# Values and keys of a half batch ahead of the next half's transposes and latent product

**Trace summary.** One profiled execution on the slowest core, in us unless ns is written; L12 is line 12 of the kernel. 1 busy time (PEld: TensorE's weight loads), 2 busy tenths in 40 slices (PEclk: granted clock), 3 DMA queues, 4 the chain that ended last, 5 costly groups with the idle time before them and its releaser, 6 DMA issues. The chain is left out here.

```text
span 1223.9 us, 22784 instructions
## 1 busy us (share of the span) xinstructions
PE 1067.1 (87%) x8587; PEld 485.5 (40%) x8588; DVE 946.9 (77%) x1457; ACT 780.4 (64%) x1552; POOL 318.6 (26%) x462
## 2 busy tenths in 40 slices
PE   6887489927777999999999999999999998887897
PEld 4676267714341222222222222222222257466654
DVE  7977533428779999999999999999999537844445
ACT  4543123314440799999999999999999956722321
POOL 4631346565741000000000000000000043065263
PEclk9977699958985899999999999999999997988999
DMA  8111023025996022102212011222010003213522
GB/s 295 71 32 39 26 53 62 27 80 85 174 239 119 2 34 33 26 11 33 33 34 33 18 19 33 34 33 33 12 25 2 3 2 130 66 43 84 82 61 80
DMA packets 88355, 70.38 MB, mean 58 GB/s; under 512 B 42132, under 2 KB 72084, under 8 KB 87480
## 3 DMA queue, kind: packets, MB, share of 16 engines
q1 hardware_dynamic: 83384, 58.96, 21.1%
q0 software_dynamic: 4864, 9.97, 4.6%
HBM read 41.44 MB, written 27.39 MB: 56 GB/s over the span
## 5 line engine op out<-in xcount | busy, mean ns | idle before, releaser
L1383 DVE TENSOR_REDUCE mx<-p_psA 128x1 f32<-128x1024 f32 x512 | 585.5, 1217 | 9.4 <-PE p_psA L1542 9.4
L1474 ACT ACTIVATE p_pt<-p_psS 128x512 f32<-128x512 f32 x1024 | 548.2, 596 | 38.1 <-PE p_psS L1564 18.5
L1577 PE MATMUL p_acc<-p_pt,V 128*32 128x256 f32 x4096 | 328.5, 392 | 15.4 <-ACT attn L1465 13.8
L1542 PE MATMUL p_psA<-K,Q 48*128 48x512 bf16 x1024 | 320.1, 395 | 9.4 <-DVE mx L1383 7.8
L1564 PE MATMUL p_psS<-Q,K 51*128 51x512 bf16 x1024 | 310.3, 384 | 0.0
L1577 PEld LDWEIGHTS p_acc<-p_pt,V 128*32 128x32 f32 x4096 | 81.9, 108 | 211.4 <-ACT p_pt L1474 110.5
L1300 POOL TENSOR_TENSOR mr<-zeros,mx 128x16 f32<-128x16 f32 x32 | 7.1, 223 | 547.1 <-DVE mx L1383 547.1
L1542 PEld LDWEIGHTS p_psA<-K,Q 48*128 48x128 bf16 x1024 | 57.1, 95 | 232.8 <-DVE mx L1383 196.2
L1564 PEld LDWEIGHTS p_psS<-Q,K 51*128 51x128 bf16 x1024 | 62.6, 93 | 18.1 <-ACT p_pt L1474 12.6
L957 ACT ACTIVATE f_h1T<-f_mod_ps 128x512 f32<-128x512 f32 x40 | 23.9, 597 | 64.4 <-PE f_mod_ps L1057 49.2
L996 DVE TENSOR_TENSOR f_h<-f_bank,b 128x512 f32<-128x512 f32 x40 | 27.7, 692 | 33.3 <-PE f_bank L1049 29.9
(11 more groups left out here) (317 smaller groups left out, 1448.4 us busy)
## 6 DMA issues: line engine op xcount, KB each, us to landing
Q<-q_rows SPq DMA_DIRECT2D x32, 192.0 KB
K<-k_rows SPq DMA_DIRECT2D x32, 192.0 KB
w<-in_w SPq DMA_DIRECT2D x2, 2048.0 KB
hrows<-h SPq DMA_DIRECT2D x8, 512.0 KB, 3.2
result<-f_shared_kept SPq DMA_DIRECT2D x12, 256.0 KB
result<-f_y SPq DMA_DIRECT2D x10, 256.0 KB
V<-v_rows SPq DMA_DIRECT2D x16, 144.0 KB
x<-in_x SPq DMA_DIRECT2D x4, 512.0 KB, 5.5
```

The costliest lines, as they stand in the source:

```text
L1383: dve.tensor_reduce(mx[v % 2][:, h, qt:qt + 1], psA[t][:], AX.X, ALU.max).then_inc(a_max, 1)
L1474: act.activation(pt[s % 2][:, head_at(s, j), :], psS[k % 3][:], ACT.Exp, scale=INV_SCALE).then_inc(s_out, 1)
L1542: mm = pe.matmul(psA[t][:, c * 512:(c + 1) * 512], Q[g % NBUF][rows, pair, q0:q0 + P], K[g % NBUF][rows, pair, c * 512:(c + 1) * 512], sta ...
L1577: mm = pe.matmul(acc[VW * h:VW * (h + 1), cols], V[g % NBUF][:, kc, h * (HD + 1):h * (HD + 1) + VW], pt[s % 2][:, h, cols], start=(kc == 0 ...
```

**Timings so far.**

| | before |
|---|---|
| median of 3 runs | 1222.69 us (1221.83 to 1229.0) |
| profiled execution, its own time | 1225.74 us |
| its span | 1223.9 us |
| TensorE busy | 1067.1 us, 87% |
| VectorE busy | 946.9 us, 77% |
| ScalarE busy | 780.4 us, 64% |
| GpSimd busy | 318.6 us, 26% |
| mean granted clock of TensorE | 0.922 of full speed |

**Task.**

```python
x = x + gb * _L0_ffn_ref(h, ...)
sa, ca, ga, sb, cb, gb = (mod[:, 0], mod[:, 1], mod[:, 2], mod[:, 3], mod[:, 4], mod[:, 5])
h = _layernorm(x, axis=-1) * (1 + ca) + sa
...
ct_q = x @ Wd_q_w + Wd_q_b
qt_c = heads(ct_q @ Wu_q_w + Wu_q_b)
qt_r = heads(_rope(ct_q @ Wq_r_w + Wq_r_b, cos, sin))
query = qt_c + qt_r
ct_kv = x @ Wd_kv_w + Wd_kv_b
kt_c = heads(ct_kv @ Wu_k_w + Wu_k_b)
kt_r = heads(_rope(x @ Wk_r_w + Wk_r_b, cos, sin))
key = kt_c + kt_r
value = heads(ct_kv @ Wu_v_w + Wu_v_b)
attn = jnp.einsum('bhqd,bhkd->bhqk', query, key) / scale
attn = jax.nn.softmax(attn, axis=-1)
```

**Patch.** Nothing is computed differently. TensorE takes the values and keys of half batch m first and then the transposes and the latent product of m + 1. ScalarE copies the values and the first part of the query of m ahead of the modulated copy and the latent of m + 1, which now follow each other. GpSimd issues two of the four gathers of m + 4 between the query's last part and the key's subtractions, and the other two behind them; the wait for the previous half batch's gather stands before the first two.

```diff
@@ -1247,11 +1247,11 @@
             def _(pool):
                 link = Link(pool, pool_step)
 
-                def gather(c):
-
-                    if c >= 1:
+                def gather(c, first=0, last=4):
+
+                    if c >= 1 and first == 0:
                         pool.wait_ge(gathered[c - 1], 64)
-                    for i in range(4 * c, 4 * c + 4):
+                    for i in range(4 * c + first, 4 * c + last):
                         pool.indirect_dma_start(
                             out=M.h[:, i, :], out_offset=None, in_=M.result0[:, :],
                             in_offset=bass.IndirectOffsetOnAxis(ap=M.slot[:, i:i + 1], axis=0)).then_inc(gathered[c], 16)
@@ -1263,12 +1263,16 @@
                     link(pool.tensor_tensor(M.rstd[:, tiles], M.ln_v[:, tiles], M.half[:, tiles], ALU.pow))
                     pool.tensor_tensor(nmr[:, tiles], M.mean[:, tiles], M.rstd[:, tiles], ALU.mult).then_inc(rstd_ready, 1)
 
-                def half(m):
+                def half_q(m):
 
                     j = slice((m % 2) * 512, (m % 2) * 512 + 512)
                     pool.wait_ge(rest1[0], m + 1)
                     pool.wait_ge(part2[0], m + 1)
                     pool.tensor_tensor(parts[m // 2 % 2][2][:, 0, j], rest[:, 0, :], parts[m // 2 % 2][1][:, 0, j], ALU.subtract).then_inc(part3[0], 1)
+
+                def half_k(m):
+
+                    j = slice((m % 2) * 512, (m % 2) * 512 + 512)
                     pool.wait_ge(full_ready[1], m + 1)
                     pool.wait_ge(part1[1], m + 1)
                     if m >= 1:
@@ -1286,9 +1290,12 @@
                 for m in range(NM):
                     if m + 2 < NM:
                         rstd(m + 2)
-                    half(m)
+                    half_q(m)
                     if m + 4 < NM:
-                        gather(m + 4)
+                        gather(m + 4, 0, 2)
+                    half_k(m)
+                    if m + 4 < NM:
+                        gather(m + 4, 2, 4)
 
                 link = Link(pool, at_step)
                 for v in range(NUNITS):
@@ -1434,12 +1441,11 @@
                 normalise(1)
                 reduced(0)
                 for m in range(NM):
+                    values(m)
+                    split(m, 0)
                     if m + 1 < NM:
                         modulated(m + 1)
-                    values(m)
-                    if m + 1 < NM:
                         reduced(m + 1)
-                    split(m, 0)
                     second(m, 0)
                     if m + 2 < NM:
                         normalise(m + 2)
@@ -1507,15 +1513,11 @@
                     for k in range(3):
                         mm = pe.matmul(psR[0][k], M.wuq1[:, k * P:(k + 1) * P], ct, start=True, stop=True)
                     mm.then_inc(u_mm, 1)
-                    if m + 1 < NM:
-                        turn(m + 1)
                     if m >= 1:
                         pe.wait_ge(v_out, m)
                     for t in range(4):
                         mm = pe.matmul(psC[:, t * P:(t + 1) * P], ct[:, t * P:(t + 1) * P], M.wukv1[:, P:2 * P], start=True, stop=True)
                     mm.then_inc(v_mm, 1)
-                    if m + 1 < NM:
-                        reduce(m + 1)
                     if m >= 1:
                         pe.wait_ge(full_ready[1], m)
                     else:
@@ -1524,6 +1526,9 @@
                     for k in range(2):
                         mm = pe.matmul(psR[1][1 + k], M.wkr1[:, k * P:(k + 1) * P], h, start=True, stop=True)
                     mm.then_inc(k_mm, 1)
+                    if m + 1 < NM:
+                        turn(m + 1)
+                        reduce(m + 1)
 
                 def a_part(s, t, c):
```

**Estimate beforehand.** The prediction took a loop through GpSimd, 14.6 us a turn, to set the pace of the projection stage ahead of layer 1's attention. Minus 8 plus 7 made about minus 1 us, hence 1222.0 us, range 1215.0 to 1229.5.

**Effect.** The edit hardly moved the run time (+0.4%).

| | before | after |
|---|---|---|
| median of 35 runs each | 1224.59 us | 1229.73 us |
| ratio to the kernel before, 95% interval | | 1.004 [1.003, 1.005] |
| span of the profiled execution | 1223.9 us | 1227.4 us |
| first transposes of the stage | 263.54 us | 264.49 us |
| attention's first maximum | 369.92 us | 375.83 us |

The change makes the kernel slower by 0.4%, some 5 us. The stage in which it acts is 4.96 us longer in the trace, about as much as the medians differ. The page of the whole span shows little of this: the mean clock is even a little higher, ScalarE's busy time hardly moves (780.4 and 780.9 us), and VectorE's grows from 946.9 to 952.2 us.

The account below looks back on a forecast made before the run.

Parts of the forecast that it names:

- What moves the end: Projection stage ahead of layer 1's attention: the instant VectorE finishes the last key moves the kernel's end one for one.
- The mechanism of the loss: GpSimd's wait for late gathers ahead of the key's subtractions delays these, then ScalarE's copies; gathers land 7 to 9 us after issue.
- the forecast's unfavourable case: Gather waits on GpSimd dominate and each of the last two turns lengthens by 3 to 4 us, giving 1230 us.
- The size of the loss: Gather wait ahead of the key's subtractions: 2 to 4 us given back at each of two or three slow gathers, plus 7.
- The size of the gain: Loop through GpSimd in the projection stage: some 2 us less in each of four half batches, about 8 us.
- a loop through GpSimd: Square root, ScalarE's normalise, key split, two GpSimd subtractions, four gathers, next square root: sets the stage's pace, 14.6 us a turn.
- The later query product: TensorE's latent product comes behind the keys, making the first query product about 2 us later, hidden behind VectorE's combine.
- The sum: Whole projection stage: minus 8 us of gain plus 7 us of loss, about minus 1 us.

**Why the prediction was wrong.**

The forecast was 1222.0 us with a range of 1215.0 to 1229.5, about 1 us faster than before; measured were 1229.73 us, 0.4% slower [0.3%, 0.5%]. The direction was missed, and the time lies just outside the range. The forecast had started from 1222.69 us, the median of three runs; over 35 runs the kernel before took 1224.59 us, so 1.9 us of the 7.7 us between forecast and result lie in the starting point.

The main cause of the outcome is the wait for the previous half batch's gather, which the change puts in front of the key's subtractions on GpSimd. GpSimd stands in it for 5.55 and 4.97 us in two of the four half batches that have one. With that one wait moved to the second two gathers and all else of the change kept, the stage took 102.53 us instead of 111.34 us and the kernel 1220.08 us, 0.9981 [0.9958, 1.0003] of the kernel before. With that one wait moved forward in the kernel before and nothing else changed, the kernel took 1233.25 us, 1.0068 [1.0041, 1.0095].

Point by point:

- **What moves the end.** The forecast said that VectorE's last key, just ahead of the attention's first maximum, moves the end one for one. It held within the scatter of single traces: the stage grew by 4.96 us, the median by 5.1 us. The two profiled executions themselves differ by only 3.5 us, because what follows the stage, the same code in both, took 853.98 us in one and 851.57 us in the other.
- **The mechanism of the loss.** It was named: gathers that land late under the stores and group loads, a wait in front of the key's subtractions, and ScalarE's values, first split and modulated copy held up behind them. The trace shows that chain. The two long waits fell into the second and fourth half batches, not into the last two, where the forecast's unfavourable case had put them. That case was priced at 1230 us; the measured time is near it, by another pair of half batches and with a smaller gain beside it.
- **The size of the loss: a term that was somewhat too small.** It was put at 2 to 4 us for each of two or three slow gathers, 7 us in all. Measured is 8.8 us of stage, from only two. Each wait of some 5 us became 6.90 and 6.32 us of idleness on TensorE, because its latent product needs ScalarE's modulated copy and nothing else was left for it to do. VectorE then stood 4.52 and 5.42 us for the query products, 9.94 us in all; with the wait moved, the waits of this kind in the same stretch were 0.54 and 0.53 us, 1.07 in all. The forecast had no term for TensorE's clock: behind the gaps the granted clock was 0.50, and the latent product took 2.08 us instead of 1.12 us, the first four query passes 3.72 instead of 1.98 us, all of it in front of VectorE. What the clock is worth in the 8.8 us no run separates; with the wait moved, four query passes also took 3.78 us in two half batches, and VectorE waited there only 0.54 and 0.53 us.
- **The size of the gain: the step that failed.** The forecast took the pace of the stage from one turn of a loop through GpSimd, 14.6 us from one square root of the norm to the next, put VectorE's work in a half batch at 10.2 us, and took some 2 us out of each of four turns, 8 us in all. The square roots of the kernel before, in the timeline of GpSimd:

```profile
283.14 1.41 POOL L1263 TENSOR_TENSOR rstd<-ln_v,half 128x4 f32<-128x4 f32 x1 [9.27 <-DVE ln_v L1331]
...
296.31 1.05 POOL L1263 TENSOR_TENSOR rstd<-ln_v,half 128x4 f32<-128x4 f32 x1
...
309.14 1.06 POOL L1263 TENSOR_TENSOR rstd<-ln_v,half 128x4 f32<-128x4 f32 x1
...
321.63 1.05 POOL L1263 TENSOR_TENSOR rstd<-ln_v,half 128x4 f32<-128x4 f32 x1
...
336.21 1.05 POOL L1263 TENSOR_TENSOR rstd<-ln_v,half 128x4 f32<-128x4 f32 x1
```

  The four turns took 13.17, 12.83, 12.49 and 14.58 us, and the one that was read is the longest. With the wait moved to the second two gathers and the rest of the change kept, they took 12.43, 12.46, 12.45 and 12.45 us. That is 2.13 us less in the turn that was read, but only 0.74, 0.37 and 0.04 us in the others: 3.28 us instead of 8, and 3.85 us for the whole stage. In these turns the pace had passed to VectorE. GpSimd now waits for VectorE's statistics ahead of each square root, and VectorE is busy for nearly all of a turn:

```profile
308.96 1.44 POOL L1263 TENSOR_TENSOR rstd<-ln_v,half 128x4 f32<-128x4 f32 x1 [1.32 <-DVE ln_v L1338]
```

```profile
309.39:321.85 12.46, 8.14 (x27) 3.96 (x27) 12.08 (x26) 6.01 (x11) 9.39 (x10) 1.00 0.94 193
```

  The second line is a window of the kernel with the wait moved: start and end, length, then busy us of TensorE, its weight loads, VectorE, ScalarE and GpSimd, then granted clock, DMA share and GB/s. VectorE has 12.08 us of work, not 10.2, because some of its operations take longer beside GpSimd's arithmetic. The same addition of two float32 halves, with a GpSimd subtraction under it and then while GpSimd stood in its wait (timeline of the changed kernel):

```profile
297.68 1.16 POOL L1271 TENSOR_TENSOR p_part<-attn,p_part 128x512 bf16<-128x512 f32 x1
...
297.89 1.49 DVE L1354 TENSOR_TENSOR attn<-attn 128x512 f32<-128x512 f32 x1
...
301.52 0.69 DVE L1354 TENSOR_TENSOR attn<-attn 128x512 f32<-128x512 f32 x1
```

  GpSimd's subtraction ended at 298.84 us and the addition 0.54 us after that. In the turn of the window two such additions took 1.49 and 1.76 us instead of 0.69 us and the combine 1.63 us instead of 1.14 us, 2.36 us more in all. VectorE's busy time in the half batch that the forecast had read was 9.80 us, 10.2 us with its small gaps; there none of these operations began beside one of GpSimd's subtractions. The Trainium skill, in "SBUF — State Buffer", section "SBUF: two separate sides", says that a VectorE operation with two SBUF inputs and a GpSimd operation that reads SBUF exclude one another for a whole instruction. The 0.69 and 1.49 us agree with it. GpSimd's small square root over 128x4 does not, and there the measurement goes before the rule: it ran from 336.21 us for 1.05 us in the kernel before, and the addition that began under it still took 0.69 us:

```profile
336.72 0.69 DVE L1347 TENSOR_TENSOR attn<-attn 128x512 f32<-128x512 f32 x1
```
- **The new order of TensorE and ScalarE.** The later query product was expected to be hidden behind VectorE's combine. It was not quite: with the wait moved VectorE stood 0.54 and 0.53 us for it in two half batches, and 1.95 us in the last turn, which has no combine. With GpSimd's part undone and only the new order kept, the stage was 3.0 us shorter than before, so the order is no loss and probably the larger part of the gain; the time of that kernel, 0.9986 [0.997, 1.0002] of before, does not prove a gain. In its trace one turn took only 11.07 us, with VectorE busy for 10.69 us (window as above):

```profile
310.66:321.73 11.07, 7.09 (x24) 3.57 (x23) 10.69 (x26) 5.79 (x11) 8.23 (x9) 0.92 0.93 187
```

  So the two gathers ahead of the key, which move GpSimd's subtractions, also cost VectorE something; over the stage they do not lose (102.53 us with them, 103.34 us without).
- **The sum.** Minus 8 and plus 7 were forecast; the stages give minus 3.85 and plus 8.8. These two add up to the measured 4.96 us by the way they are taken, as both are differences to the kernel with the wait moved. Of the 6 us by which the sum was off, 4.15 us lie in the gain and 1.8 us in the loss.

Why the gathers land late was read from the traces only. In the changed kernel the two that were waited for were issued up to 294.70 and 324.12 us. Stores of values and queries were being issued around the first (from 291.50 and 298.87 us), loads of head groups from 316.53 us on and then stores around the second. No run took those transfers away, so how much of the delay is theirs stays open.

**What to carry to other kernels.**

A wait belongs with the instruction that needs it, and as late in the engine's order as that allows. Issuing transfers earlier to fill idle time is good only if it brings no wait forward with it: here the two early gathers did not lengthen the stage, and the wait in front of them cost 8.8 us. Before a wait is moved forward on an engine that looks little used (GpSimd was 26% busy), read how long it lasted at its worst in the trace and follow what stands behind it on every engine down to the one that sets the end, with TensorE's clock behind the gap. Take the pace of a loop from all its turns: here the one turn that was read, 14.6 us, was the longest of four, and the others had 0.04 to 0.74 us to give. And take an engine's work per turn from a turn with its neighbours busy, not from one in which they wait.

**What the runs showed of the hardware.**

Gathers of the same kind landed much later in the busy part of the stage. DMA issues (of GpSimd for the gathers, of SyncE for the stores), count, KB of each where known, and median us from issue to landing, first the kernel before from 250 to 272 us:

```profile
h<-result,slot POOLq DMA_INDIRECT x14, 2.6
```

and the changed kernel from 286 to 345 us:

```profile
h<-result,slot POOLq DMA_INDIRECT x16, 7.7
v_rows<-p_vout SPq DMA_DIRECT2D x4, 144.0 KB, 7.9
v_rows<-attn SPq DMA_DIRECT2D x4, 144.0 KB, 11.0
```

The median went from 2.6 to 7.7 us, and stores of only 144 KB took 7.9 and 11.0 us as well. The Trainium skill, in "DMA: Bandwidth & Descriptors", section "Anatomy of one DMA — SWDGE (gpsimd) path", fits the duration of one DMA issued by GpSimd as 2.0 us plus its bytes over 436,000; that makes an estimate of 2.15 us for the 64 KB of one gather. The quiet part of the trace is near it, the busy part is more than three times as long.
